# Deformable sampling: tap blocks and plane widths from a table row per 48-pixel step, with four block widths in place of three

**Profile.** The page is one execution under the profiler, slowest core; times in us unless marked ns, Lnnn a source line. Parts: engine busy times, 40 slices in busy tenths (PEclk is TensorE's granted clock), DMA queues, the critical chain, the costliest instruction groups (busy, mean ns, idle before and its releaser), DMA issues. The chain is left out here.

```text
span 15622.4 us, 313933 instructions
## 1 busy us (share of the span) xinstructions
PE 11368.5 (73%) x69680; PEld 8702.4 (56%) x69681; DVE 12898.5 (83%) x7182; ACT 6039.5 (39%) x9083; POOL 8950.8 (57%) x3107
## 2 busy tenths in 40 slices
PE   5887657775777777777777777777777777777764
PEld 2444345554665666566556656655666566556653
DVE  5555379997898899899989989898998899899873
ACT  1222123333444444444444444444444444444430
POOL 0000066644677667767766776676666667766740
PEclk9998855556999899999999999999999999999987
DMA  3334366651000011000000010110000000000119
GB/s 106 105 111 126 111 162 179 179 161 61 29 30 32 29 35 38 30 27 27 31 30 29 29 33 32 34 35 29 30 29 29 31 29 29 30 29 29 35 48 260
DMA packets 752350, 963.24 MB, mean 62 GB/s; under 512 B 234473, under 2 KB 678761, under 8 KB 743530
## 3 DMA queue, kind: packets, MB, share of 16 engines
q1 hardware_dynamic: 647786, 796.87, 17.7%
q10 hardware_dynamic: 104448, 165.18, 3.4%
HBM read 544.00 MB, written 417.91 MB: 62 GB/s over the span
## 5 line engine op out<-in xcount | busy, mean ns | idle before, releaser
L1277 POOL TENSOR_TENSOR c_part<-c_hx,c_hy x1536 | 5139.6, 3352 | 2738.5 <-DVE c_vol L1312 2738.5
L1389 PE MATMUL c_acc<-c_ident,c_prod_a 128*128 128x128 f32 x26442 | 3683.7, 295 | 2581.7 <-DVE c_prod_a L1331 2571.1
L1389 PEld LDWEIGHTS c_acc<-c_ident,c_prod_a 128*128 128x128 f32 x26442 | 3167.7, 151 | 3348.6 <-DVE c_prod_a L1331 3335.3
L1331 DVE TENSOR_TENSOR c_prod_a<-c_coef,c_patch 128x1920 f32 (+3 forms) x2052 | 3834.8, 1869 | 552.0 <-PE c_acc L1389 286.1
L1312 DVE TENSOR_TENSOR c_vol<-c_vol,c_part x1536 | 3421.6, 2228 | 642.0 <-issue 455.3
L1088 ACT ACTIVATE c_coef<-c_vol x2052 | 1261.1, 615 | 6051.9 <-DVE c_prod_b L1331 5711.5
L1331 DVE TENSOR_TENSOR c_prod_b<-c_coef,c_patch 128x1920 f32 (+3 forms) x2052 | 3445.9, 1679 | 3.3 <-PE c_acc L1389 3.1
L1389 PE MATMUL c_acc<-c_ident,c_prod_b 128*128 128x128 f32 x23616 | 3205.9, 288 | 152.5 <-DVE c_prod_b L1331 111.9
L1389 PEld LDWEIGHTS c_acc<-c_ident,c_prod_b 128*128 128x128 f32 x23616 | 2811.0, 149 | 397.6 <-DVE c_prod_b L1331 369.3
L1423 PE MATMUL c_acc<-c_zero_x,c_zero_w 128*128 128x384 bf16 x10260 | 2098.6, 337 | 119.8 <-issue 116.4
L1240 POOL TENSOR_TENSOR c_hx<-c_hx,c_om x576 | 1802.7, 3158 | 30.4 <-issue 17.6
(11 more groups left out here) (188 smaller groups left out, 6828.2 us busy)
## 6 DMA issues: line engine op xcount, KB each, us to landing
c_patch<-v_d SPq DMA_DIRECT2D x432, 424.0 KB, 3.9
om_d<-b_omst SPq DMA_DIRECT2D x144, 864.0 KB, 5.6
c_om<-om_d ACTq DMA_DIRECT2D x192, 648.0 KB, 4.1
b_raw<-x_d SPq DMA_DIRECT2D x576, 192.0 KB, 3.9
v_d<-a_zero SPq DMA_DIRECT2D x36, 2448.0 KB, 19.9
v_d<-a_zero SPq DMA_DIRECT2D x32, 1296.0 KB, 20.4
a_xh<-in_x SPq DMA_DIRECT2D x64, 576.0 KB
x_d<-a_tmp SPq DMA_DIRECT2D x64, 576.0 KB, 7.5
```

The lines of the kernel that those rows point to most:

```text
L1277: nc.gpsimd.tensor_tensor(dst, *hats_of(src, wy, wx), ALU.mult).then_inc(part_ready, 1)
L1331: nc.vector.tensor_tensor(out[:, 0:n * CCOL].rearrange("p (s x c) -> p s x c", s=n, c=GC), cf.rearrange("p (s x) -> p s x", x=BLK).unsquee ...
L1389: last = nc.tensor.matmul(acc[:, at + j * P:at + (j + 1) * P], prod[:, s * CCOL + j * P:s * CCOL + (j + 1) * P], ident[:], is_transpose=Tr ...
```

**Timings so far.**

| what | value |
|---|---|
| median of 3 runs | 15,610.3 us (15,602.31 to 15,614.21) |
| the profiled execution's own time | 15,624.17 us |
| its span | 15,622.4 us |
| VectorE (DVE) busy | 12,898.5 us, 83% |
| TensorE (PE) busy, its weight loads (PEld) | 11,368.5 us, 73%; 8,702.4 us, 56% |
| GpSimd (POOL) busy | 8,950.8 us, 57% |
| ScalarE (ACT) busy | 6,039.5 us, 39% |
| transposes of `prod_a`, of `prod_b` | 26,442 and 23,616, three for a shift of a plane |
| plane products on VectorE | 2,052 of `prod_a` and 2,052 of `prod_b` |
| granted TensorE clock, mean | 0.872 of full speed |

**Task.**

```python
value = (x @ Wv + bv).reshape(B, H, W, G, GC)
dw = depthwise_conv3x3(inp, Wdw) + bdw
om = dw.transpose(0, 2, 3, 1) @ Wom + bom      # per group: 9 taps x (dx, dy), 9 masks
...
for k, (ky, kx) in enumerate(taps):            # 9 taps
    px = base_x + (kx - 1 + dx[k]);  py = base_y + (ky - 1 + dy[k])
    out = out + bilinear(value, px, py) * mask[k]
out = out.reshape(B, H, W, C) @ Wo
return x + out
```

**Modification.** In place of one table row for each pair of image and group, there is one for each step of 48 pixels: stage B keeps the extremes of each 48-pixel chunk apart, and the chain that computes words and biases runs over six times the elements. Stage C loads a step's words (21 integers, in a ring of 8 rows) and its bias with the step's offsets. The first shift and plane of a group and the number of its planes are still those of the whole group. A tap block may be 4, 5, 6 or 7 wide and high (16 forms in place of 9), a plane has at least 4 shifts and a group at least 4 planes.

```diff
-NPAR = PAR_T + NTT
-WIDTHS = (5, 6, WIN)
+NPAR = 5
+WORD_T = TAPS
+NWORD = WORD_T + NTT
+WORD_RING = 8
+WIDTHS = (4, 5, 6, WIN)
...
-                    nc.vector.tensor_reduce(ends[:, which, :, 2 * i + h], omst[h][:, 0:2 * G * TAPS], axis=AX.X,
+                    nc.vector.tensor_reduce(ends[:, j, which, 2 * i + h], omst[h][:, 0:2 * G * TAPS], axis=AX.X,
                                             op=op).then_inc(reduced, 1)
-                if i == TH - 1 and h == 1:
-                    dve.wait_ge(reduced, FREE_OM + 2 * (m + 1))
-                    for which, op in ((0, ALU.min), (1, ALU.max)):
-                        nc.vector.tensor_reduce(end[:, which], ends[:, which], axis=AX.X, op=op).then_inc(end_ready, 1)
...
+            def image_ends(b, which):
+
+                dve.wait_ge(end_t, 2 * b + which + 1 + FREE_END)
+                turned = ps[0:n72, 6:8].rearrange("p a n -> p (a n)")[:, 0:NBLK * P].rearrange("p (q n) -> p q n", q=NBLK)
+                dst = tapend[:, which, :, bass.ds(b, 1)].rearrange("p q a -> p (q a)")
+                nc.vector.tensor_reduce(dst, turned, axis=AX.X, op=(ALU.min, ALU.max)[which]).then_inc(tap_ready, 1)
...
-            shape = [B, G, NTT, TAPS]
+            shape = [B, NQ, NTT, TAPS]
...
-NPARSTEP = 79
+NPARSTEP = 89
...
-            eng.reg_load(reg, par[:, bass.ds(at, 1)])
+            eng.reg_load(reg, words[:, bass.ds(at, 1)])
...
                 act.dma_start(om[:, bass.ds(c & 1, 1)].rearrange("p a q n -> p (a q) n"),
                               om_d[:, bass.ds(c, 1)].rearrange("q a p k x -> p (a q) (k x)")).then_inc(om_in, 16)
+                act.dma_start(words[:, bass.ds((c & (WORD_RING - 1)) * NWORD, NWORD)], word_d[bass.ds(c, 1)]).then_inc(om_in, 16)
+                act.dma_start(bias[:, bass.ds(c & 1, 1)].rearrange("p a n -> p (a n)"),
+                              bias_d[bass.ds(c, 1)].to_broadcast([P, 2 * TAPS])).then_inc(om_in, 16)
...
-                                act.wait_ge(om_in, c * 16 + 16)
+                                act.wait_ge(om_in, c * 48 + 48)
...
                         hold(pe, copied, c + 1)
+                        hold(pe, om_in, c * 48 + 48)
                         zeros(at, True)
                         with pe.Fori(0, ny * nx) as e:
-                            pe.reg_mov(plane_at, bg * NPAR + PAR_T)
+                            pe.reg_mov(plane_at, (c & (WORD_RING - 1)) * NWORD + WORD_T)
```

More of the change, by code:

```diff
@@ L106, in build @@
     par_d = nc.dram_tensor("par_d", [BG, NPAR], I32).ap()
-    bias_d = nc.dram_tensor("bias_d", [BG, 2 * TAPS], FP32).ap()
+    word_d = nc.dram_tensor("word_d", [BG * NBLK, NWORD], I32).ap()
+    bias_d = nc.dram_tensor("bias_d", [BG * NBLK, 2 * TAPS], FP32).ap()
     norm_d = nc.dram_tensor("norm_d", [B, K2 * C, 2], FP32).ap()
     stage_a(nc, x, w1, b1, w2, b2, consts, x1_d, v_d, norm_d)
-    stage_b(nc, wv, bv, wdw, bdw, wom, bom, consts, x1_d, norm_d, om_d, v_d, par_d, bias_d)
-    stage_c(nc, consts, om_d, v_d, par_d, bias_d, samp_d)
+    stage_b(nc, wv, bv, wdw, bdw, wom, bom, consts, x1_d, norm_d, om_d, v_d, par_d, word_d, bias_d)
+    stage_c(nc, consts, om_d, v_d, par_d, word_d, bias_d, samp_d)
     stage_d(nc, wo, consts, x1_d, samp_d, out)
@@ L546, in stage_b @@
         vst = [room.sb(f"vst{h}", [P, G, BLK, GC]) for h in range(2)]
[L547 to L558, removed]
+        ends = room.sb("ends", [P, 2, 2, NBLK, 2 * G * TAPS])
+        tapend = room.sb("tapend", [2 * G * TAPS, 2, NBLK, B])
+        n72, NQ = 2 * G * TAPS, NBLK * G
+        NF, NR, NG = NBLK * n72, NQ * NTT * TAPS, 2 * G
+        def room_at(tile, at, *shape):
+            n = int(np.prod(shape))
+            flat = tile[0:B].rearrange("p a y w x -> p (a y w x)")[:, at:at + n]
+            if len(shape) == 1:
+                return flat
+            names = "abcd"[:len(shape)]
+            return flat.rearrange(f"p ({' '.join(names)}) -> p {' '.join(names)}", **dict(zip(names, shape)))
@@ new lines, in stage_b @@
+        f = room_at(xn[0], 0, 16, NF)
+        reach, reach2 = (room_at(xn[1], j * NR, NQ, NTT, TAPS) for j in range(2))
+        s_lo, s_end = (room_at(xn[1], 2 * NR + j * NQ * NTT, NQ, NTT) for j in range(2))
+        words = room_at(xn[1], 2 * NR + 2 * NQ * NTT, G, NBLK, NWORD)
+        bias = room_at(xn[1], 2 * NR + 2 * NQ * NTT + NQ * NWORD, G, NBLK, 2 * TAPS)
+        par = room_at(xn[0], 16 * NF, G, NPAR)
+        fi = room.sb("fi", [B, NF], I32)
+        pari, wordi = room.sb("pari", [B, G, NPAR], I32), room.sb("wordi", [B, G, NBLK, NWORD], I32)
@@ L559, in stage_b @@
         ps = room.ps("ps", [P, 8, BANK])
         (weights_in, cleared, w_ready, nb_ready, normed, padded, dw_step, om_ps, copied,
-         reduced, end_ready, end_t, tap_ready, par_t, step, par_out, spare) = room.sems(
+         reduced, end_t, tap_ready, par_t, step, par_out, spare) = room.sems(
             "weights_in cleared w_ready nb_ready normed padded dw_step om_ps copied "
-            "reduced end_ready end_t tap_ready par_t step par_out spare")
+            "reduced end_t tap_ready par_t step par_out spare")
@@ L682, in _ @@
             dve.sem_inc(reduced, FREE_OM)
+            dve.sem_inc(tap_ready, FREE_END)
             dve.wait_ge(weights_in, 16 * NW)
@@ L727, in _ @@
                     before = (lambda: nc.s_assert_within(pair - 1, 0, B // 2 - 2) * PAIR + PAIR + q - 2) if q < 2 else (lambda: m - 2)
-                    unless_first(dve, pair, q < 2, lambda: reduce(before(), old // 2, old % 2))
+                    unless_first(dve, pair, q < 2, lambda: reduce(before(), (q - 2) % PAIR // SLOTS, old // 2, old % 2))
                     taps(m, j, i, h, range(5, DW))
[L730 to L733, removed]
+                    if q in (10, 11):
+                        image_ends(pair * 2, q - 10)
+                    if q in (4, 5):
+                        unless_first(dve, pair, True, lambda: image_ends(nc.s_assert_within(pair * 2 - 1, 0, B - 1), q - 4))
             for h in range(2):
-                reduce(B * SLOTS - 2 + h, TH - 1, h)
-            image_ends(B - 1)
+                reduce(B * SLOTS - 2 + h, 1, TH - 1, h)
+            for which in range(2):
+                image_ends(B - 1, which)
             dve.wait_ge(par_t, 1)
@@ L745, in link @@
                 dve.wait_ge(step, done[0])
-            koff = tap[:]
             nk = G * TAPS
             by_tap = lambda t: t.rearrange("p (q k) -> p q k", k=TAPS)
-            row = lambda j, w=n72: f[:, j, 0:w]
-            over = lambda t, q: t.unsqueeze(2).to_broadcast([B, q, TAPS])
+            by_chunk = lambda t: t.rearrange("p (n q k) -> p n q k", n=NBLK, k=TAPS)
+            half = lambda t, a: t.rearrange("p (n a m) -> p n a m", n=NBLK, a=2)[:, :, a]
+            row = lambda j, w=NF: f[:, j, 0:w]
+            group = lambda t: t.unsqueeze(1).unsqueeze(3).to_broadcast([B, NBLK, NG, TAPS])
+            koff = by_chunk(row(15))
             V = nc.vector
@@ L756, in floor @@
                 link(V.tensor_copy(dst, fi[:, 0:src.shape[1]]))
[L757 to L762, removed]
+                link(V.tensor_tensor(row(14, src.shape[1]), dst, src, ALU.is_gt))
@@ new lines, in floor @@
+                link(V.tensor_tensor(dst, dst, row(14, src.shape[1]), ALU.subtract))
+            lo, hi, small, mins, o, wid, t_lo, t_end, ty_lo, ty_end, tx_lo, tx_end = (row(j) for j in range(12))
+            first, last, count, width, slow, fast, blocks, tmp8 = (small[:, j * NG:(j + 1) * NG] for j in range(8))
+            by_group = mins[:, 0:NBLK * NG].rearrange("p (n q) -> p q n", n=NBLK)
+            link(V.tensor_copy(row(15).rearrange("p (n m) -> p n m", n=NBLK), tap[:].unsqueeze(1).to_broadcast([B, NBLK, n72])))
@@ L763, in _ @@
             for which, dst in ((0, lo), (1, hi)):
-                link(V.tensor_tensor(row(13), ps[0:B, 6, 256 + which * n72:256 + (which + 1) * n72], koff, ALU.add))
-                link(V.tensor_scalar(row(14), row(13), -float(FAR), float(FAR), ALU.max, ALU.min))
-                floor(dst, row(14))
+                link(V.tensor_tensor(row(12), ps[0:B, 6 + which, 0:NF], row(15), ALU.add))
+                link(V.tensor_scalar(row(13), row(12), -float(FAR), float(FAR), ALU.max, ALU.min))
+                floor(dst, row(13))
@@ L767, in _ @@
             link(V.tensor_scalar(hi, hi, 1.0, float(FAR), ALU.add, ALU.min))
-            link(V.tensor_reduce(first, by_tap(lo), axis=AX.X, op=ALU.min))
-            link(V.tensor_reduce(last, by_tap(hi), axis=AX.X, op=ALU.max))
+            link(V.tensor_tensor(wid, hi, lo, ALU.subtract))
+            for src, dst, op in ((lo, first, ALU.min), (hi, last, ALU.max), (wid, width, ALU.max)):
+                link(V.tensor_reduce(mins[:, 0:NBLK * NG], by_tap(src), axis=AX.X, op=op))
+                link(V.tensor_reduce(dst, by_group, axis=AX.X, op=op))
@@ L778, in _ @@
             link(V.tensor_tensor(blocks, blocks, slow, ALU.max))
```

(121 more changed lines are left out.)

60 lines of the change are left out of this document (22 added, 38 removed).

**Predicted.** VectorE's instruction lengths were taken to set the sampling stage's time. From 15,610 us, 940 us of removed work and 180 us of added costs gave 14,850 us, 8 in 10 between 14,550 and 15,180.

**Outcome.** About level: a run takes 0.35% more time than it did.

The changed kernel takes 15,667.1 us (15,644.74 to 15,683.15, 7 runs) against 15,610.3 us before: a ratio of 1.0035, 95% interval 1.0024 to 1.0047. It is slower by 57 us. The forecast was 14,850 us.

A forecast was written before the change was run, and what follows sets the result against it.

The forecast's parts named there:

- What bounds the stage: Sampling stage: VectorE busy 10,317 of 11,454 us, other engines mostly wait for it, so its instruction lengths set the time.
- deeper branching and two more loads a step: Sampling stage: the choice among more forms and the additional loads, mostly hidden, add 40 us.
- The strongest other way: Sampling stage: extremes hardly shrink, shorter instructions expose 16-way branches, 0.3 us on 3,600 instructions: 15,750 us; slower 0.04.
- The work removed: VectorE in the sampling stage: smaller blocks save 410 us on volume adds, fewer shifts 530 us on planes, together 940 us.
- The wait before a step's first add: Sampling stage: this 455 us wait grows by some 90 us, as GpSimd's mask products keep their size.
- Between the stages: Before sampling, running alone: table arithmetic on six times the elements adds 35 us, more reductions 15 us.

**Why the prediction was wrong.**

**What bounds the stage (failed).** The prediction said that VectorE's instruction lengths set the time, because VectorE was busy 10,317 of 11,454 us and the other engines waited for it. That holds only while the computing of a round (an add and the two products of a plane) is longer than the stream that brings it: a word loaded into a register for the add and one for the plane, a tree of branches on each, address arithmetic, updates. The mean round before had 5.75 us of computing and a pitch (time from one add's start to the next one's) of 5.65 us: in most rounds the stream was hidden. After the change it had 5.07 us of computing and a pitch of 5.45 us. With the loops and the number of instructions of the changed kernel kept and all blocks made smallest, 2.87 us of computing still took 4.38 us. The main cause of the outcome is this: VectorE's computing in the sampling stage fell by 1,007 us, and the gaps between its instructions grew by about 920 us, 610 us of them idle time in which it waited for nothing but its own stream. The prediction had put all new gaps at 130 us (40 for branches and loads, 90 before the first adds); that is 790 of the 817 us by which it missed.

The Trainium skill, "Perfetto Trace Analysis", section "Sequencer Loop", says that an engine's sequencer reads each instruction in turn, pushes those for the engine into a queue and carries out control instructions itself. The traces agree: in the changed kernel about ten instructions of the stream lie between one computing instruction and the next, and most take 0.06 to 0.36 us to the start of the next one where they don't wait.

**The price of the sixteen forms (a term mis-sized).** The prediction allowed 40 us for deeper branching and two more loads a step. The stream got longer as the work got shorter. Rounds with 4.5 to 5.0 us of computing had a median pitch of 4.73 us before and 5.26 us after; with a row per step but only three widths 4.72 us (for rounds of 4.0 to 4.5 us it was 4.55, 4.78 and 4.55 us, a smaller step). That kernel, which holds everything of the change but the fourth width and the lower minima, took 15,330.6 us, so the two together cost 336 us net of what they save. In the traces that is about 165 us from the first to the last add of the steps and 181 us from the last add of a step to the first of the next. Of these 181 us some 125 are at the 31 changes of group: the gap before a group's first add is 9.6 us on average, 5.6 us with three widths. In these the instruction queue fetches five packets of 8 KB, which it does not with three widths, and VectorE's stream stands 2.9 us at the branch that closes the group's loop, at each of the 31 changes and with a packet issued each time; with three widths that branch takes 0.31 us at most. That a fetch of instructions is costly is shown at full size by the kernel before with four widths alone: 959 packets in the stage, five for each of its 192 steps, and 16,523.4 us, 909 us more than before.

Only part of the miss is the fourth width's. The row per step with three widths took 755 us from VectorE's computing and added 320 us of gaps; the fourth width with the lower minima took 252 us more and added 598 us of gaps.

The Trainium skill, "Advanced Engine Details and Errata", section "ISA Cache", gives an engine's sequencer (other than TensorE's) 32 KB for instructions in two lines of 256 instructions each. That fits bursts at each change of group or of step once a loop spans more than two lines, but no run here measured a loop's length against it; why the four widths cost a fetch each step in one kernel and only each group in the other stays open.

**The strongest other way (the mechanism right, its chance too low).** The sentence on the slower end named shorter instructions that expose the branches of the 16-way choice, and 15,750 us; it made this hang on extremes that hardly shrink, and slower had a chance of 0.04. Its sum doesn't fit that condition: 0.3 us on 3,600 instructions are 1,080 us, and 15,750 comes out only if the full gain of 940 us is taken off as well. So summed, it is nearly what happened: the gaps grew by 0.26 us for each add or product pair, and the gain came too. The blocks shrank, as the next part says, and the stream showed nevertheless. The signs were there before the change: 455 us of the add's idle time and 154 us of `prod_a`'s were "issue", and in the trace rounds of under 4.5 us of computing already had a pitch of 4.5 us.

**The work removed (right in its sum, by luck; both terms off).** Adds were to fall by 410 us and products by 530, 940 together. Measured 619 and 388, 1,007 together. A plane lost 0.49 shifts (8.13 to 7.64) where 0.65 were forecast. The adds' mean fell by 0.40 us and not by 0.27, but that isn't all smaller blocks: adds that began while GpSimd was idle fell by 0.21 us (1.67 to 1.45), an estimate of 325 us over 1,536 adds if the others shrank alike. The rest is that fewer adds met GpSimd at work, 663 in place of 1,069, which longer gaps can bring about: in the kernel before, with five semaphore increments after each add and its blocks unchanged, the adds took 185 us less. By these estimates the narrower blocks removed about 710 us, the gaps cost 920 us, and fewer meetings with GpSimd gave back 290.

**The wait before a step's first add (mis-sized, and put down to the wrong engine).** It was to grow by 90 us because GpSimd's mask products keep their size. The gaps before first adds grew by 239 us in sum (523 to 762), and GpSimd is not what ended most of them: over the run, the adds' waits for it were 181 us before and 185 us after, and its first block for the eight adds of a step was ready 4.5 us before the add on average before the change and 6.6 us after. Of the 239 us, 137 are at the changes of group, where the fetches are; the rest is spread over the other steps, in the stream that sets up the next one.

**Between the stages (mis-sized).** 50 us were allowed and 132 measured, of which the table arithmetic is 30 us where 35 were forecast. The rest is in stage B, where TensorE now turns the extremes twelve times an image instead of twice: VectorE's waits for TensorE's `b_ps` (results in PSUM) before its depthwise products sum to 112 us there, where the kernel before had 0.9 us. That TensorE is held up by the wait for the last minima and maxima in front of these transposes was read from the program and not tried.

**How sure the cause is.** Five semaphore instructions after each add, 0.47 us of pure stream and no computing, made the changed kernel 438 us slower and the kernel before 199 us slower. So 60% of added stream shows now and 27% did before. Part of that difference is GpSimd's: the gaps alone grew by 67% of the added stream now and by 49% before, where the adds then met GpSimd less and got 185 us shorter. The change moved the stage further from computing towards the stream, which already set part of its time before. The waits for TensorE and ScalarE before `prod_a` also grew, by 93 and 145 us; whether they are a cause of their own or come from the same shift was not separated.

**What to carry to other kernels.**

Where an engine runs short instructions behind register loads and branches, compare the pitch of a round (one turn of its shortest repeating group of instructions) with its computing time and look at the shortest rounds: where the pitch stops falling is the floor, and shortening instructions below it gives nothing. Busy time can also fall because an engine meets another less often, so check what a shorter instruction owes to less work. A finer choice of sizes has a price on every instruction that chooses, and a larger one if the loop must then be fetched again; here three widths with finer tables gained 1.9%, four widths with them lost 0.4%. Look at the instruction queue's packet count after any change that unrolls or adds forms.

**What the runs showed of the hardware.**

- A compare and branch in VectorE's stream lasts 43 to 80 ns, but 0.165 us pass on average from its start to that of the next instruction of the stream (20,196 of them in stage C of the changed kernel, with times over 0.45 us counted as 0.45). The times differ widely: a tenth lie under 0.08 us and a tenth over 0.26 us. The Trainium skill, "Advanced Engine Details and Errata", section "Control Flow Timing", gives about 108 ns for one; the mean measured here is half as much again.
- A register load from SBUF holds the stream for 0.35 us (3,680 of them), and a semaphore increment for 0.095 us.
- Overlap is not all or nothing: rounds of 5.0 to 5.5 us of computing, above the floor of 4.4 to 4.8 us, still lost 0.23 us each in the changed kernel. Why they lose it was not tried.
- An instruction's duration isn't its work alone: VectorE's add took 2.47 us on average where GpSimd was computing as it began and 1.67 us where it was idle, in the kernel before.
- An engine that is 83% busy can be busy 7% less and finish no sooner.
